# Block inversions taken apart into single products and differences, and new orders of the work

## The edit

A part of stage IV is now one product or one difference, on both engines: 62 parts to a group where VectorE had 31 (a product and its difference together) and GpSimd 4 for its first 16 steps (4 steps each). GpSimd's share stays parts 0 to 31 of groups 1 and 2. The scratch of the products is one buffer for each engine and parity of the group, where it was one for each engine, and the wait of a group's first part for the end of the group before on that engine goes. Three memsets on GpSimd (the two X64 and U[1]) become stages Zm0 to Zm2 in its order. The transposes of x wait for their bank. The order strings of all five engines and the banks are new; five pairs of fillers are left of eight. The new orders are cut here to the parts around the inversions, the row splits and the end.

```diff
-DVE_STEPS = [(s, s + 1) for s in range(STEPS)]
-POOL_STEPS = [(s, min(s + 4, STEPS)) for s in range(0, STEPS, 4)]
...
 pe:
-        Ra2.2 Lc0.3 W3.0 Rq2.2 Ld0.3 Rb2.2 Le0.3 Rd2.2 Lf0.3 Ra3.2 Rb0.3 OT0.1 OT1.1 Rd0.3 Rc2.2 Ra1.3 OUT0.1
-        Rb1.3 Rb3.2 Rd1.3 Rq3.2 Rc3.2 Ra2.3 OUT1.1 Rb2.3 Rq2.3 Rd2.3 Rc2.3 OT0.2 Ra3.3 Rq3.3 OT1.2 Rb3.3 SQ0.3
-        SQ1.3 Rc3.3 OUT0.2 OUT1.2 G1.3 OT0.3 OT1.3 OUT0.3 OUT1.3""",
+        Lf0.1 P4.3 Rb0.1 Rb3.0 Rd0.1 Rq3.0 Rc3.0 Ra1.1 G0.3 Rb1.1 SQ0.2 Rd1.1 G1.3 Ra2.1 OT0.0 Rb2.1 OT1.0 OUT0.0
...
+        Ra3.2 Rd0.3 QK1.3 Ra1.3 SQ1.3 Rq3.2 Rb1.3 Rb3.2 Rd1.3 OT1.1 Rc3.2 Ra2.3 OUT0.1 Rb2.3 Rq2.3 Rd2.3 Rc2.3 OT0.2
+        Ra3.3 OUT1.1 OT1.2 Rb3.3 Rq3.3 Rc3.3 OUT0.2 OUT1.2 W3.0 W4.0 OT0.3 OT1.3 OUT0.3 OUT1.3""",
 dve:
-        XT1.0 Fth0.0 Ca0.0 Cb0.0 Cc0.0 Ca1.0 Cb1.0 Cc1.0 Ft0.0 Ca2.0 Cb2.0 Ca3.0 Cb3.0 Zlog0.0 Fth1.0 Ft1.0
-        Zlog1.0 Ca4.0 Cb4.0 Ca5.0 Cb5.0 SK.0 Zdec0.0 Zsplit.0 Ca0.1 Fth2.0 Cb0.1 Fu0.0 Cc0.1 GR.0 Ft2.0 BB0.0
...
-        IV0.0 IV1.0 IV2.0 IV3.0 IV4.0 IV5.0 IV6.0 IV7.0 IV8.0 IV9.0 IV10.0 IV11.0 Fu5.0 IV12.0 IV13.0 BB3.1
+        XT1.0 Ca0.0 Cb0.0 Cc0.0 Ca1.0 Fth0.0 Cb1.0 Cc1.0 Ca2.0 Cb2.0 Zlog0.0 Ft0.0 Zlog1.0 Ca3.0 Fth1.0 Cb3.0 Ca4.0
+        Cb4.0 Zdec0.0 Fth2.0 Zsplit.0 Ca5.0 Cb5.0 SK.0 Ca0.1 Cb0.1 Cc0.1 GR.0 Ft1.0 BB0.0 BB1.0 BB2.0 BB3.0 SK.1 Ft2.0
+        GR.1 Ca1.1 Fu0.0 BB0.1 BB1.1 IV0.0 Cb1.1 IV1.0 BB2.1 IV2.0 BB3.1 IV3.0 Cc1.1 IV4.0 Ca2.1 IV5.0 IV6.0 Fu1.0
...
+        Ca3.2 IV38.1 QK0.0 IV39.1 Cb3.2 IV40.1 Lt.0 IV41.1 GR.2 IV42.1 Ca4.2 IV43.1 Cb4.2 IV44.1 Ld0.0 Ld1.0 IV45.1
 pool:
-        Zx0.0 Zx1.0 Zx2.0 Zx3.0 Cd2.0 Cd3.0 Zx4.0 Cd4.0 Cd5.0 Zc.0 SK.0 SK.1 Rk0.0 Rk1.0 Cd2.1 IV0.1 Cd3.1 Cd4.1
+        Zm0.0 Zx0.0 Zx1.0 Zm1.0 Zm2.0 Zx2.0 Zx3.0 Cd2.0 Zx4.0 Cd3.0 Cd4.0 Zc.0 Cd5.0 SK.0 SK.1 Cd2.1 Rk0.0 IV0.1 IV1.1
...
-        blkt = two("blkt", 256)
+        blkt = [two(f"blkt{j}", 136) for j in range(2)]
...
-        def invert_blocks(eng, n, p, steps, scratch, before):
-
-            sub = C["sub"]
-            if (n, steps[0]) in before:
-                wait(eng, sub, before[n, steps[0]], 2 * STEPS)
-            if steps[0] == 0:
+        def invert_blocks(eng, n, p, k, scratch):
+
+            sub, s = C["sub"], k // 2
+            r, w = s // 2 + 1, STEPS - s
+            t = scratch[p][:, 0:r * w].rearrange("p (r t) -> p r t", r=r)
+            if k == 0:
                 wait(eng, C["dgr"], n, 2)
                 wait(eng, C["eye"], n, 1)
-            for s in range(*steps):
-                r, w = s // 2 + 1, STEPS - s
-                t = scratch[:, 0:r * w].rearrange("p (r t) -> p r t", r=r)
+            wait(eng, sub, n, k)
+            if k % 2 == 0:
                 col = blkU[p][:, 0:r, s:s + 1].to_broadcast([P, r, w])
                 row = blkB[p][:, s:s + 1, s + 1:32].to_broadcast([P, r, w])
-                wait(eng, sub, n, 2 * s)
                 eng.tensor_tensor(t, col, row, ALU.mult).then_inc(sub.sem(n), 1)
-                wait(eng, sub, n, 2 * s + 1)
+            else:
                 u = blkU[p][:, 0:r, s + 1:32]
                 eng.tensor_tensor(u, u, t, ALU.subtract).then_inc(sub.sem(n), 1)
...
+                def set_zero(n, p, j):
+                    t = (*X64, U[1])[j]
+                    pool.memset(t[:, :], 0.0).then_inc(s_init, 1)
...
-                for t in (*X64, U[1]):
-                    pool.memset(t[:, :], 0.0).then_inc(s_init, 1)
...
                 def transpose_x(n, p, kk):
                     pe.wait_ge(s_c, 16)
+                    wait_bank(pe, "XT", kk, 0)
```

More of the change, by code:

```diff
@@ L77 @@
     pe="""
[L78 to L82, removed]
@@ L83 @@
-        Ld0.1 E1.3 GR.3 E2.3 G1.1 E3.3 Rq3.0 Le0.1 Ra3.0 P3.3 Lf0.1 P4.3 P5.3 Rb0.1 Rb3.0 Rd0.1 QK0.2 Rc3.0
-        SQ0.2 Ra1.1 G0.2 Rb1.1 QK1.2 Rd1.1 Lc0.2 G1.2 OT0.0 TV.3 Ra2.1 OT1.0 Ld0.2 Rq2.1 QK0.3 Rb2.1 Le0.2
-        OUT0.0 Rd2.1 Lf0.2 OUT1.0 Rb0.2 Rq3.1 Ra3.1 Rc2.1 Rd0.2 QK1.3 Ra1.2 SQ1.2 Rb3.1 Rb1.2 Rc3.1 Rd1.2 G0.3
-        Ra2.2 Lc0.3 W3.0 Rq2.2 Ld0.3 Rb2.2 Le0.3 Rd2.2 Lf0.3 Ra3.2 Rb0.3 OT0.1 OT1.1 Rd0.3 Rc2.2 Ra1.3 OUT0.1
-        Rb1.3 Rb3.2 Rd1.3 Rq3.2 Rc3.2 Ra2.3 OUT1.1 Rb2.3 Rq2.3 Rd2.3 Rc2.3 OT0.2 Ra3.3 Rq3.3 OT1.2 Rb3.3 SQ0.3
@@ L88 @@
-        SQ1.3 Rc3.3 OUT0.2 OUT1.2 G1.3 OT0.3 OT1.3 OUT0.3 OUT1.3""",
-    act="""
[L90 to L99, removed]
@@ L100 @@
-    dve="""
-        XT1.0 Fth0.0 Ca0.0 Cb0.0 Cc0.0 Ca1.0 Cb1.0 Cc1.0 Ft0.0 Ca2.0 Cb2.0 Ca3.0 Cb3.0 Zlog0.0 Fth1.0 Ft1.0
-        Zlog1.0 Ca4.0 Cb4.0 Ca5.0 Cb5.0 SK.0 Zdec0.0 Zsplit.0 Ca0.1 Fth2.0 Cb0.1 Fu0.0 Cc0.1 GR.0 Ft2.0 BB0.0
-        BB1.0 BB2.0 BB3.0 SK.1 Ca1.1 Fu1.0 Fu2.0 Cb1.1 Fu3.0 Cc1.1 Ca2.1 Cb2.1 GR.1 Fu4.0 BB0.1 BB1.1 BB2.1
-        IV0.0 IV1.0 IV2.0 IV3.0 IV4.0 IV5.0 IV6.0 IV7.0 IV8.0 IV9.0 IV10.0 IV11.0 Fu5.0 IV12.0 IV13.0 BB3.1
[L105 to L116, removed]
@@ L117 @@
-    pool="""
-        Zx0.0 Zx1.0 Zx2.0 Zx3.0 Cd2.0 Cd3.0 Zx4.0 Cd4.0 Cd5.0 Zc.0 SK.0 SK.1 Rk0.0 Rk1.0 Cd2.1 IV0.1 Cd3.1 Cd4.1
-        IV1.1 Cd5.1 IV2.1 Tc.0 IV3.1 SK.2 Cd2.2 Rk2.0 Cd3.2 Rk0.1 Cd4.2 IV0.2 Cd5.2 IV1.2 IV2.2 Tc.1 IV3.2 Cd2.3
-        SK.3 Rk0.2 Cd3.3 Cd4.3 Rk1.1 Rk1.2 Rk2.1 FN.0 Tc.2 Cd5.3 Tc.3 Rk0.3 Rk2.2 Rk1.3 FN.1 Rk2.3 FN.2 FN.3""",
+        XT0.0 XT1.0 P0.0 P1.0 Fsum0.0 Fsum1.0 W0.0 W1.0 W2.0 P2.0 P3.0 Zlin.0 P4.0 G0.0 GR.0 P5.0 Zsum.0 Fsum2.0
+        Zrow.0 TK.0 P0.1 P1.1 G1.0 E0.0 E1.0 E2.0 E3.0 GR.1 TV.0 TK.1 E0.1 G0.1 E1.1 Fu0.0 E2.1 G1.1 P2.1 SQ0.0 E3.1
@@ new lines @@
+        Fu1.0 P3.1 Fu2.0 Fu3.0 P4.1 P5.1 G0.2 E0.2 P0.2 Fu4.0 TV.1 Fu5.0 G1.2 P1.2 Fd0.0 QK0.0 Fd1.0 P2.2 SQ1.0 TK.2
+        P3.2 P4.2 P5.2 E1.2 P0.3 E2.2 GR.2 Lc0.0 QK1.0 E3.2 Ld0.0 SQ0.1 Le0.0 P1.3 Lf0.0 Rb0.0 Rd0.0 QK0.1 Ra1.0 SQ1.1
+        P2.3 TK.3 Rb1.0 P3.3 Rd1.0 E0.3 Ra2.0 E1.3 GR.3 Rq2.0 Rb2.0 Lc0.1 Rd2.0 E2.3 Ld0.1 Rc2.0 E3.3 Le0.1 TV.2 Ra3.0
+        Lf0.1 P4.3 Rb0.1 Rb3.0 Rd0.1 Rq3.0 Rc3.0 Ra1.1 G0.3 Rb1.1 SQ0.2 Rd1.1 G1.3 Ra2.1 OT0.0 Rb2.1 OT1.0 OUT0.0
+        Lc0.2 Rc2.1 Rd2.1 Ld0.2 Rq2.1 Le0.2 TV.3 OUT1.0 Lf0.2 Ra3.1 Rb0.2 P5.3 Rq3.1 Rd0.2 QK1.1 Ra1.2 SQ1.2 Rb3.1
@@ new lines @@
+        QK0.2 Rb1.2 Rc3.1 Rd1.2 QK1.2 QK0.3 Ra2.2 Lc0.3 Rq2.2 SQ0.3 Ld0.3 Rb2.2 Le0.3 Rd2.2 OT0.1 Lf0.3 Rc2.2 Rb0.3
+        Ra3.2 Rd0.3 QK1.3 Ra1.3 SQ1.3 Rq3.2 Rb1.3 Rb3.2 Rd1.3 OT1.1 Rc3.2 Ra2.3 OUT0.1 Rb2.3 Rq2.3 Rd2.3 Rc2.3 OT0.2
+        Ra3.3 OUT1.1 OT1.2 Rb3.3 Rq3.3 Rc3.3 OUT0.2 OUT1.2 W3.0 W4.0 OT0.3 OT1.3 OUT0.3 OUT1.3""",
+    act="""
+        XT0.0 Fsum0.0 P0.0 Fsum1.0 H0.0 P1.0 Fsum2.0 P2.0 Fsum3.0 H1.0 P3.0 H2.0 Zexp.0 P4.0 Zdec0.0 H3.0 H4.0 P5.0
+        TK.0 P0.1 H5.0 G0.0 G1.0 H0.1 Zdec1.0 E0.0 E1.0 E2.0 E3.0 TK.1 E0.1 G0.1 P1.1 E1.1 Fu0.0 E2.1 TV.0 E3.1 P2.1
+        Fu1.0 H1.1 G1.1 P3.1 Fu2.0 H2.1 SQ0.0 P4.1 Fu3.0 H3.1 P5.1 G0.2 Fu4.0 H4.1 Fu5.0 G1.2 P0.2 Fd0.0 H5.1 TV.1
+        Fd1.0 P1.2 H0.2 P2.2 TK.2 H1.2 SQ1.0 P3.2 H2.2 P4.2 E0.2 E1.2 E2.2 Lc0.0 Lc1.0 E3.2 H3.2 Ld0.0 Ld1.0 Le0.0
+        Le1.0 P5.2 H4.2 Lf0.0 Rb0.0 P0.3 Lf1.0 Rd0.0 H5.2 SQ0.1 H0.3 P1.3 SQ1.1 TK.3 Rb1.0 E0.3 P2.3 Rb2.0 Lc0.1 Lc1.1
+        E1.3 E2.3 Rq2.0 Ld0.1 E3.3 Le0.1 Le1.1 Ld1.1 TV.2 Lf0.1 Rb0.1 Rd0.1 Rb3.0 Rq3.0 Rc2.0 H1.3 Lf1.1 H2.3 G0.3
+        Rb1.1 Rc3.0 G1.3 P3.3 OT0.0 OT1.0 SQ0.2 Rb2.1 P4.3 Lc0.2 Lc1.2 Rq2.1 Ld0.2 H3.3 Le0.2 TV.3 Ld1.2 Le1.2 Lf0.2
+        Lf1.2 Rb0.2 Rq3.1 P5.3 Rd0.2 Rb3.1 H4.3 Rb1.2 H5.3 Rc2.1 Rc3.1 SQ1.2 Lc0.3 Lc1.3 Ld0.3 Rb2.2 Ld1.3 Le0.3 Le1.3
+        OT0.1 Lf0.3 SQ0.3 Rq2.2 Rb0.3 Lf1.3 Rd0.3 SQ1.3 Rc2.2 Rb1.3 Rb3.2 Rq3.2 OT1.1 Rc3.2 Rb2.3 Rq2.3 OT0.2 Rb3.3
+        OT1.2 Rq3.3 Rc2.3 Rc3.3 OT0.3 OT1.3""",
@@ new lines @@
+    dve="""
+        XT1.0 Ca0.0 Cb0.0 Cc0.0 Ca1.0 Fth0.0 Cb1.0 Cc1.0 Ca2.0 Cb2.0 Zlog0.0 Ft0.0 Zlog1.0 Ca3.0 Fth1.0 Cb3.0 Ca4.0
+        Cb4.0 Zdec0.0 Fth2.0 Zsplit.0 Ca5.0 Cb5.0 SK.0 Ca0.1 Cb0.1 Cc0.1 GR.0 Ft1.0 BB0.0 BB1.0 BB2.0 BB3.0 SK.1 Ft2.0
+        GR.1 Ca1.1 Fu0.0 BB0.1 BB1.1 IV0.0 Cb1.1 IV1.0 BB2.1 IV2.0 BB3.1 IV3.0 Cc1.1 IV4.0 Ca2.1 IV5.0 IV6.0 Fu1.0
+        IV7.0 IV8.0 IV9.0 IV10.0 IV11.0 IV12.0 Cb2.1 IV13.0 Ca3.1 IV14.0 IV15.0 Fu2.0 IV16.0 Cb3.1 IV17.0 IV18.0 SQ0.0
+        IV19.0 IV20.0 Ca4.1 IV21.0 IV22.0 Cb4.1 IV23.0 Fu3.0 IV24.0 IV25.0 IV26.0 IV27.0 IV28.0 IV29.0 IV30.0 Fu4.0
+        IV31.0 Ca5.1 IV32.0 IV33.0 IV34.0 Cb5.1 IV35.0 IV36.0 IV37.0 IV38.0 Fu5.0 IV39.0 IV40.0 Ca0.2 IV41.0 IV42.0
+        Cb0.2 IV43.0 IV44.0 IV45.0 IV46.0 IV47.0 IV48.0 IV49.0 IV50.0 IV51.0 IV52.0 IV53.0 IV54.0 IV55.0 IV56.0 IV57.0
+        IV58.0 IV59.0 IV60.0 IV61.0 Cc0.2 Ca1.2 IV32.1 Cb1.2 IV33.1 Cc1.2 IV34.1 Ca2.2 IV35.1 Cb2.2 IV36.1 SK.2 IV37.1
+        Ca3.2 IV38.1 QK0.0 IV39.1 Cb3.2 IV40.1 Lt.0 IV41.1 GR.2 IV42.1 Ca4.2 IV43.1 Cb4.2 IV44.1 Ld0.0 Ld1.0 IV45.1
+        QK1.0 IV46.1 BB0.2 IV47.1 BB1.2 IV48.1 BB2.2 IV49.1 BB3.2 IV50.1 IV51.1 Ca5.2 IV52.1 IV53.1 IV54.1 IV55.1
+        Cb5.2 IV56.1 IV57.1 Ca0.3 IV58.1 Cb0.3 IV59.1 Cc0.3 IV60.1 IV61.1 Ra1.0 SQ1.0 QK0.1 SQ0.1 SK.3 Ca1.3 Rd1.0
+        Cb1.3 SQ1.1 Ra2.0 Lt.1 Cc1.3 GR.3 Rd2.0 Ld0.1 Ld1.1 Rs2.0 BB0.3 BB1.3 Ca2.3 Ra3.0 BB2.3 BB3.3 IV32.2 IV33.2
```

(9 more changed lines are left out.)

24 lines of the change are left out of this document (13 added, 11 removed).

## The computation

```python
xn = _layernorm(x, axis=-1)
qkv = _causal_dwconv_silu(xn @ qkv_w.T, conv_w)          # 4 taps
q, k = _l2norm(q) * DK ** (-0.5), _l2norm(k)             # k, v shared by 4 heads
alpha = exp(log_sigmoid(xn @ gk_w.T) / 16.0); beta = sigmoid(xn @ b_w.T)
def step(Sstate, inp):
    q_t, k_t, v_t, a_t, b_t = inp
    Sstate = Sstate * a_t[..., None, None]
    v_pred = jnp.einsum('bhk,bhkv->bhv', k_t, Sstate)
    delta = (v_t - v_pred) * b_t[..., None]
    Sstate = Sstate + jnp.einsum('bhk,bhv->bhkv', k_t, delta)
    return (Sstate, jnp.einsum('bhk,bhkv->bhv', q_t, Sstate))
o = o * rsqrt(mean(o * o, axis=-1) + EPS) * out_norm_w * silu(xn @ g_w.T)
s = o.reshape(B, S, H * DV) @ o_w.T
g = _silu(_bitlinear(sigmoid(_bitlinear(xn, w1)) * _bitlinear(xn, w2), w3))
return x + s * g
```

## Baseline

| | before |
|---|---|
| time, median of 3 runs | 234.82 us (233.6 to 235.03) |
| span of the profiled execution, slowest core | 230.1 us |
| spans of the 8 cores | 226.5 to 230.1 us |
| TensorE matmuls busy | 193.8 us, 84% |
| VectorE busy | 184.6 us, 80% |
| ScalarE busy | 130.2 us, 57% |
| GpSimd busy | 77.3 us, 34% |
| chain that ended last, by engine | VectorE 36%, TensorE 25%, issue 11%, DMA 11%, GpSimd 8%, ScalarE 4% |

### Its profile

How to read it: one execution, slowest core, us unless ns; L and a number is a source line. 1 busy time by engine, 2 the same in 40 slices (tenths; PEclk the granted TensorE clock), 3 DMA queues, 4 the chain that set the end, 5 groups by cost and what they waited for, 6 DMA issues and landing times.

```text
span 230.1 us, 4392 instructions; the slowest of 8 cores (226.5 to 230.1 us)
## 1 busy us (share of the span) xinstructions
PE 193.8 (84%) x1436; PEld 139.6 (61%) x1436; DVE 184.6 (80%) x531; ACT 130.2 (57%) x303; POOL 77.3 (34%) x145
## 2 busy tenths in 40 slices
...
GB/s 138 261 304 279 84 1 201 23 136 85 0 61 174 130 57 0 3 192 93 43 3 93 16 104 154 6 1 3 0 159 119 0 3 0 1 28 66 0 91 46
DMA packets 32641, 18.16 MB, mean 79 GB/s; under 512 B 26924, under 2 KB 28780, under 8 KB 32620
## 3 DMA queue, kind: packets, MB, share of 16 engines
q1 hardware_dynamic: 32620, 17.90, 30.3%
...
...
## 4 chain that ended last, share of the span: by engine, by line
DVE 36%; PE 25%; issue 11%; DMA 11%; POOL 8%; ACT 4%; SPq 3%; POOLq 1%; DVEq 0%; ACTq 0%
DVE blkt L357 9%; DVE blkU L360 5%; PE bank L552 4%; PE bank L700 3%; DVE outs L1123 3%; DVE xall L360 3%; PE bank L624 3%; DVE cacc L1004 3%; POOL blkU L360 3%; DMA U<-tri_d 3%; POOL blkt L357 2%; PE bank L728 2%; DMA diag<-BP 2%; DMA blkB<-diag 2%; DMA rows<-rowp 2%
## 5 line engine op out<-in xcount | busy, mean ns | idle before, releaser
L552 PE MATMUL bank<-xnT,wt 128*128 128x259 f32 (+1 forms) x96 | 32.9, 480 | 3.0 <-DMA wt<-in_wa 1.3
L1004 DVE SCALAR_TENSOR_TENSOR cacc<-bank,cwt,cacc 128x256 f32<-128x256 f32 (+3 forms) x56 | 32.5, 592 | 1.5 <-ACT cacc L823 0.4
L552 PEld LDWEIGHTS bank<-xnT,wt 128*128 128x128 f32 x96 | 18.1, 201 | 11.7 <-issue 5.6
L465 POOL TENSOR_TENSOR cacc<-cacc,last_tap 128x256 f32<-128x256 f32 x16 | 11.6, 727 | 19.5 <-DVE cacc L1004 19.5
L563 PE MATMUL bank<-wg,xnT 128*128 128x512 f32 x32 | 15.1, 595 | 0.4 <-DVE w L1095 0.4
L624 PE MATMUL bank<-wot,outs 128*128 128x256 f32 x64 | 15.0, 382 | 0.0
L841 ACT ACTIVATE QT<-cacc 128x256 f32<-128x256 f32 x16 | 6.7, 417 | 14.5 <-DVE cacc L1004 8.7
L1108 DVE SCALAR_TENSOR_TENSOR outs<-outs,eG,bank 128x128 f32<-128x128 f32 x32 | 8.9, 341 | 7.2 <-PE bank L718 6.9
L507 POOL COPY T<-T 32x512 f32<-32x512 f32 x4 | 2.4, 599 | 34.5 <-DVE T L1061 34.5
L823 ACT ACTIVATE cacc<-bank,cwt 128x256 f32<-128x256 f32 (+1 forms) x24 | 13.0, 548 | 1.5 <-PE bank L552 1.4
L357 DVE TENSOR_TENSOR blkt<-blkU,blkB 128x126 f32<-128x126 f32 (+22 forms) x46 | 12.3, 268 | 1.7 <-DMA blkB<-diag 0.2
...
## 6 DMA issues: line engine op xcount, KB each, us to landing
...
```

The source lines that it names most:

```text
L465: pool.tensor_tensor(a, a, last_tap[t % 2][:, :], ALU.add).then_inc(C["tapped"].sem(n), 1)
L552: mm = pe.matmul(bank("P", t, n)[:, 0:SEQ - lo], wt[:, t, kk, :], xnT[:, kk, lo:SEQ], start=(kk == 0), stop=(kk == KD - 1))
L1004: dve.scalar_tensor_tensor(a, b, cwt[:, n, t, 3 - d:4 - d], a, ALU.mult, ALU.add).then_inc(C["conv"].sem(n), 1)
```

## On the chip

Change in run time: +2.0%.

The changed kernel takes 240.06 us (median of 4 runs, 236.87 to 245.68) against 234.93 us before: a ratio of 1.020 with a 95% interval of 1.0125 to 1.0279. It is slower by 2%, about 4.7 us. Ratios leave out runs in which one die was disturbed or that were over 1.5% above the fastest of their kernel, medians of times hold all runs, and the means of spans further down leave out the disturbed ones alone.

The account below looks back on a forecast made before the run. VectorE was taken as the limit where the change acts, TensorE after that. Half of 5.2 us of gaps plus 2 us from TensorE and the front gave 4.6 us off 234.8: 230.3 us, between 226.0 and 235.5.

Parts of the forecast that it names:

- The gaps saved: VectorE's inversions: 43 more places with a foreign operation between two dependent ones, about 0.12 us each, about 5.2 us in all.
- VectorE's arithmetic stays the same: On VectorE: the arithmetic does not change, and GpSimd still does the first 16 steps of groups 1 and 2.
- Half of the gaps on the path that sets the end: Of 5.2 us of VectorE gaps, half counts, since the last 27 us before the tail wait for TensorE.
- The front: Row splits stand ahead of a ternary step and two taps, so the store of the rows starts 2 to 3 us earlier.
- TensorE's term: Three of eight filler pairs go and the gate's last projections move ahead of the full stretch: 1 to 3 us less.
- The way named for a slower end: Inside inversions, operations waiting for TensorE or ScalarE make some 20 of 43 places cost 0.3 us each; about 238 us.

## Review

### Why the prediction was wrong

Forecast was 230.3 us, between 226.0 and 235.5, faster by 4.6 us. The kernel became slower by 2.0%, about 4.7 us.

The main cause of the slowdown is that the new orders let VectorE and GpSimd invert blocks at the same time. GpSimd begins group 1's steps at 64.2 us, where it was 71.9, and VectorE is in group 0's until 83.7 us, where it was 74.1. Both read two operands from SBUF, and VectorE's operations go at GpSimd's pace: 0.47 us instead of 0.26 at 78 us. Group 0's 62 operations take 21.1 us instead of 16.0. With GpSimd's operations of group 1 cut to one column each, with the same order and GpSimd as long at them, the changed kernel took 1.006 times (1.0013 to 1.0107) the time of the kernel before, instead of 1.020 (1.0125 to 1.0279). That is 1.4 of the 2.0%. The same cut beside a second edit (a ternary step moved ahead on VectorE) took the mean span of the cores from 234.0 us in 4 executions to 231.2 us in 10.

This explains why the kernel is slower than before, and not the whole way from the forecast: 0.98 was forecast, and without the collision the kernel is at 1.006, with the second edit at 0.999 (0.9946 to 1.0038). The account of VectorE, medians of the 8 cores of one execution each, shows where the forecast gain went (waiting for the first 1.2 us of the span is in no row, and medians don't add up exactly):

| us | before | changed | changed, with the cut |
|---|---|---|---|
| durations of the 184 operations of the inversions | 48.5 | 55.3 | 52.1 |
| durations of all other operations | 157.5 | 156.6 | 156.9 |
| overlap of neighbours, to be taken off | 21.9 | 26.2 | 26.3 |
| gaps under 0.1 us | 8.0 | 6.0 | 6.0 |
| waits over 0.1 us | 33.0 | 38.0 | 38.0 |
| end of VectorE's last operation | 226.5 | 230.7 | 228.0 |

- The gaps saved: right in mechanism, and somewhat more than forecast. The forecast was 43 more places where other work stands between two dependent operations, at 0.12 us each, 5.2 us in all. The trace has 43 more such places, 4.3 us more overlap and 2.0 us less of short gaps, together 6.3 us.
- "VectorE's arithmetic stays the same": this is the step that failed. Instructions and sizes do stay the same, their durations don't. The inversions' operations take 55.3 us instead of 48.5, which is 6.7 us and more than the gaps gave. 5.2 us of it are group 0's and 1.7 us group 3's; these 1.7 are three operations beside GpSimd's taps and products of K, and they stay with the cut. The block stages beside such products take 2.7 us more. The scaling of the layer norm, from beside which two of three memsets of GpSimd went, takes 2.2 us less, which the forecast did not have either. The working of the forecast asked for what VectorE does, and not for what GpSimd does in the same microseconds. The kernel before showed the price already, in the short stretch in which both inverted:

```profile
71.66 0.22 DVE L357 TENSOR_TENSOR blkt<-blkU,blkB 128x56 f32<-128x56 f32 x1
71.89 0.24 POOL L357 TENSOR_TENSOR blkt<-xall,c 128x31 f32<-128x31 f32 x1 [19.82 <-DMA c<-diag]
71.91 0.29 DVE L360 TENSOR_TENSOR blkU<-blkU,blkt 128x56 f32<-128x56 f32 x1
```

- Half of the gaps on the path that sets the end: this did not come either. With the cut, durations, overlap and short gaps together are 3.5 us less than before, and the waits 4.9 us more, so the end came no earlier. Part of the 4.9 is chance: the profiled execution of the kernel before had a mean span of 228.6 us, where its 24 executions have 230.7, and in three profiled executions of kernels with orders close to those of before the waits were 35.6 to 36.7 us; in the four with the new orders they were 37.4 to 38.0.
- The front: the step itself was right. The row splits did move ahead, and the store of the rows starts 2.5 us earlier (36.6 to 34.1 us on the median core), inside the 2 to 3 us of the forecast; group 0's inversion starts 2.5 us earlier too (55.8 to 53.3). But VectorE's waits before the 55th us are 12.8 us instead of 9.2, so it starts earlier with less work done. Three more executions with the front of before had 9.4 to 11.4 us, and one more with the new front 12.0, so the difference may be nearer to 2 us. Moving a ternary step of 2.6 us into the idle time removed a wait of 2.3 us and made one of 2.0 us behind it; no gain of it is shown.
- TensorE's term, 1 to 3 us for three pairs of fillers and the gate's projections: mis-sized. From the first transpose of group 3's inverses to VectorE's last operation it is 48.3 us instead of 48.7, so 0.4 us.
- The way named for a slower end, work inside the inversions that waits for TensorE or ScalarE and holds them up, at 6 us in all: it came in part, at about half the size. Inside the inversions VectorE waits 3.4 us where it waited 0.2, none of it inside group 0's on the median core, 1.9 in group 1's and 1.7 in group 3's, and part of it for DMA rather than for TensorE. With the cut these waits are as long or longer, so they come from the orders and not from the collision.

Open is what the ratio leaves with the cut, 0.6% (0.1 to 1.1%); by the mean spans, 230.7 us both before and with the cut, there is nothing left. Open is too which part of the missing gain of 2% is due to what: seen in traces and not tested apart are the 3.6 us by which the inversions' operations are still longer with the cut, nearly all of it in eight operations beside GpSimd's taps and products of K, and the waits of the front and of the joining.
